# Transposes of the next block in the banks of the product with v, and the first scores in one run

## The chip, the core and the metric

The kernel runs on one core of a Trainium2 chip. The metric is the device time of one execution in microseconds (us). Times within a profile are counted from the start of its span. The engines are called as the profile calls them: PE (TensorE's matmuls) and PEld (its weight loads), DVE (VectorE), ACT (ScalarE), POOL (GpSimd), SP (SyncE, which issues most DMAs).

## What is computed

One transformer layer in float32 over 4 x 2048 tokens of width 512: a layer norm, attention with 16 heads of width 32, and a mixture of 8 experts of which each token takes 2.

```python
x = x + attention(layernorm(x), Wq, bq, Wk, bk, Wv, bv, Wo, bo)
x = x + experts(layernorm(x), Wg, We)      # softmax gate, top 2 of 8, We: 8 x 512 x 512
```

By the reference's index order the heads of one token attend to one another: the scores are a 16 x 16 matrix per token, and the result, heads x tokens x 32, is reshaped to tokens x 512 without a transpose back. What matters for the change is which matrix products follow each other.

## The kernel before, in words

The first stage (`mixing_stage`) goes over 16 blocks of 512 tokens (`NB`); the second (`experts_stage`) over tiles of 128 gathered rows per expert. Each engine has a program of its own, written out by hand in the order in which it runs; the engines meet at semaphores alone. In the first stage PE's program for block b (`iteration`) weaves three things: the attention of block b, the projections to q, k and v of the next block p = b + 1, and the routing of the block before, r = b - 1.

All fp32 products with weights are made of three matmuls of rounded parts (`PRODUCTS`): each activation chunk is split in an upper part (ACT's `split_chunk`, a rounding copy out of PSUM, semaphore `xT_hi`) and a low part (DVE's `split_chunk`, the difference, semaphore `xT_lo`).

PSUM has eight banks here, two to each tile: `sc` (scores), `pv` (product with v), `pr` (projections), `gp` (transposes and the output projection).

The head of block b on PE, as it is before the change:

- half of the first scores of block b, `scores(b, 0, 0, 4)`: 32 matmuls into `sc`. They wait for q and k of the block, for the routing of two blocks before, and for the softmax to have read `sc`.
- `transpose_chunk(p, 0)` and `(p, 1)`: 4 transposes each, into the two banks of `gp`. From block 2 on each waits for DVE's addition (`added`) that reads the same bank after the last output projection of the block before. The first also waits for the normalised rows (`ln1`).
- the other half of the first scores.
- `transpose_chunk(p, 2)` and `(p, 3)` into the same two banks; each waits for the low half of the chunk that was there (`xT_lo`).
- `project(p, 0, 4)`: four output chunks of 12 matmuls each; the first waits chunk by chunk for the low halves.

Ahead of the head stands `project_out(b - 1, 1)`, the output projection of the second half of the block before, which waits for `a_lo`, the low half of the attention output, and writes both banks of `gp`. Later in the block come the second scores (`scores(b, 1, 0, 8)`, 64 matmuls in one run), directly followed by `transpose2(r, 0)` to `(r, 3)`, 16 transposes for the routing of the block before, in four banks (`pv` and `gp`), and `project(p, 4, 6)`.

On DVE the head is: two additions (`add(r, 1, 0)`, `add(r, 1, 1)`), a statistic, the low halves of chunks 0 and 1, a statistic and the variances, the low halves of chunks 2 and 3, then the maxima and the differences of the first scores. On ACT: the four upper halves, then a root. SP loads the rows of the block after next into `xin` when all four chunks of p are transposed (`tp_ready`).

Ahead of block 0 PE transposes chunks 0 to 3 of block 0 (the third and fourth wait for the low halves of the first two) and makes its 12 projections. In the same stretch ACT rounds the weights of q (in four pieces), k and v, then evacuates the projections.

Of the kernel before, what the change touches and what calls it, by code (L numbers as in the profile page):

```python
# [26 lines left out]
F32 = mybir.dt.float32  # L27
# [3 lines left out]
ALU = mybir.AluOpType  # L31
# [3 lines left out]
P = 128  # L35
# [5 lines left out]
C = E // P  # L41
BLK = 512
NB = TOK // BLK
TPB = BLK // P
HPC = P // D
OCT = P // H
NA, NC = 4, 4
NG, NU = 2, 2
# [210 lines left out]
def mixing_stage(nc, block, sem, sb, mem, x, wqkvT, bqkv, woT, bo, wg, we, identity, consts, first, late, qkv, xs, marks, out):  # L259
# [8 lines left out]
    w_split, xT, xin, outs, kdi, diag = mem.w_split, mem.xT, mem.xin, mem.outs, mem.kdi, mem.diag  # L268
    qst, vst, v4, wts, wtsT, a_split = mem.qst, mem.vst, mem.v4, mem.wts, mem.wtsT, mem.a_split
    wo, x2, xn2, xT2, ident, bias, wgp, cst = mem.wo, mem.x2, mem.xn2, mem.xT2, mem.ident, mem.bias, mem.wgp, mem.cst  # L270
# [26 lines left out]
    sc, pv, pr, gp = mem.sc, mem.pv, mem.pr, mem.gp  # L297
# [10 lines left out]

    pv_banks = [pv[:, OCT // 2 * i:OCT // 2 * (i + 1)].rearrange("p t c w -> p (t c w)") for i in range(2)]

    def t2_bank(r, c):
        if isinstance(r, int) and r >= NB - 2:
            return gp[:, 0 if r == NB - 1 else c % 2, :]
        return pv_banks[c] if c < 2 else gp[:, c % 2, :]
# [26 lines left out]
    xT_hi = sem("xT_hi")  # L341
    xT_lo = sem("xT_lo")
# [16 lines left out]
    a_lo = sem("a_lo")  # L359
# [3 lines left out]
    added = sem("added")  # L363
# [24 lines left out]
    def known(b):  # L388
        return isinstance(b, int)
# [155 lines left out]
    def _(act):  # L545
# [7 lines left out]

        def split_chunk(p, c):
            act.wait_ge(tp_ready, p * C + c + 1)
            nc.scalar.copy(xT[:, 0, c, :], gp[:, c % 2, :]).then_inc(xT_hi, 1)  # L556

        def evacuate(p, o):
            if not (known(p) and p == 0 and o < SLOTS):
# [57 lines left out]
        def iteration(b, projects, routes, normalises):  # L617
# [4 lines left out]
            if projects:  # L622
                for c in range(C):
                    split_chunk(p, c)
# [70 lines left out]
        for c in range(C):  # L695
            split_chunk(0, c)
# [74 lines left out]
    def _(dve):  # L771
# [21 lines left out]
        def split_chunk(p, c):  # L793
            dve.wait_ge(xT_hi, p * C + c + 1)
            dve.tensor_tensor(
                xT[:, 1, c, :], gp[:, c % 2, :], xT[:, 0, c, :].bitcast(F32), ALU.subtract).then_inc(xT_lo, 1)

        def maxima(b, u):
            dve.wait_ge(sc_ready, b * NU + u + 1)
# [440 lines left out]
    @block.tensor  # L1240
    def _(pe):
        def transpose_chunk(p, c):
            if c >= 2:
                pe.wait_ge(xT_lo, p * C + c - 1)
            elif not (known(p) and p < 2):
                pe.wait_ge(added, (p - 2) * TPB + 2 + c + 1)
            for t in range(TPB):
                if c == 0:
                    pe.wait_ge(ln1, p * LN_STEPS + LN_STEPS - TPB + t + 1)
                mm = pe.transpose(gp[:, c % 2, t * P:(t + 1) * P], xin[:, t, c * P:(c + 1) * P], ident[:, :])  # L1250
            mm.then_inc(tp_ready, 1)

        def project(p, first, last):
# [19 lines left out]
        def scores(b, u, first, last):  # L1273
            if u == 0 and first == 0:
                pe.wait_ge(q_in, b * (16 * NA) + 16 * NA)
                pe.wait_ge(k_in, b * (16 * NA) + 16 * NA)
                if not (known(b) and b < 2):
                    pe.wait_ge(pl, (b - 1) * P_STEPS)
            if first == 0 and not (known(b) and b == 0 and u == 0):
                pe.wait_ge(shift_done, b * NU + u)  # L1280
            for t in range(first, last):
                for c in range(NC):
                    token = u * (NC * OCT) + c * OCT + t
                    mm = pe.matmul(  # L1284
                        sc[c * W:(c + 1) * W, t * NA:(t + 1) * NA, :],
                        qst[:, :, :].rearrange("p h (g o) -> p o (h g)", g=NG)[:, token, :],
                        kdi[:, :, :, :].rearrange("p a h (o g) -> p o (a h) g", g=NG)[:, token],
                        start=True, stop=True)
            if last == OCT:
                mm.then_inc(sc_ready, 1)  # L1290

        def times_v(b, u):
            pe.wait_ge(v4_done, b * NU + u + 1)
            pe.wait_ge(diag_act, b * NU + u + 1)
            if known(b) and b == NB - 1 and u == 1:
                pe.wait_ge(diag_dve, 1)
            pe.wait_ge(diag_pool, b * NU + u + 1)
            if not (known(b) and b == 0 and u == 0):
                pe.wait_ge(a_lo, b * NU + u)
            if u == 0 and not (known(b) and (b == 0 or b == NB - 1)):  # L1300
                pe.wait_ge(xT2_done, (b - 1) * C + 2)
            for t in range(OCT):
                for a in range(NA):
                    mm = pe.matmul(pv[a * D:(a + 1) * D, t, :, :], v4[:, a, t, :], diag[:, t * NA + a, :, :],  # L1304
                                   start=True, stop=True)
            mm.then_inc(pv_ready, 1)
# [18 lines left out]
        def transpose2(r, c):  # L1325
            last = known(r) and r == NB - 1
            if last and c >= 1:
                pe.wait_ge(xT2_done, r * C + c)
            elif last:
                pe.wait_ge(added, NB * TPB)  # L1330
            elif not (known(r) and r == NB - 2):
                if c == 0:
                    pe.wait_ge(a_lo, (r + 1) * NU)
                    pe.wait_ge(xT_lo, (r + 2) * C + C)
            elif c >= 2:
                pe.wait_ge(xT2_done, r * C + c - 1)
            else:
                pe.wait_ge(added, r * TPB + 2 + c + 1)
            for t in range(TPB):
                if c == 0:  # L1340
                    pe.wait_ge(ln2, r * LN_STEPS + LN_STEPS - TPB + t + 1)
                mm = pe.transpose(  # L1342
                    t2_bank(r, c)[:, t * P:(t + 1) * P], xn2[:, t, c * P:(c + 1) * P], ident[:, :])
            mm.then_inc(t2_ready, 1)

        def logits(b, r, c):
            lg, _ = gate_banks(r)
            if c == 0:
                if known(r) and r == NB - 1:
                    pe.wait_ge(added, NB * TPB)  # L1350
                elif known(r) and r == NB - 2:
                    pe.wait_ge(out_done, NB * OUTS)
                else:
                    pe.wait_ge(shift_done, b * NU + NU)
                if not (known(r) and r == 0):
                    pe.wait_ge(pl, r * P_STEPS)
            pe.wait_ge(xT2_done, r * C + c + 1)
            for q in range(P // 32):
                on = slice(32 * q, 32 * q + 32)
                mm = pe.matmul(lg[on, :], wgp[:, c, :], xT2[:, c % 2, :, on], start=(c == 0), stop=(c == C - 1))  # L1360
            mm.then_inc(lg_ready, 1)
# [14 lines left out]
        def iteration(b, projects, routes, normalises):  # L1376
            r, p = b - 1, b + 1
            if known(b) and b == NB - 1:
                scores(b, 0, 0, OCT)
                scores(b, 1, 0, OCT)  # L1380
                for c in range(C):
                    transpose2(r, c)
                    if c % 2 == 1:
                        logits(b, r, c - 1)
                        logits(b, r, c)
                times_v(b, 0)
                project_out(b, 0)
                count_chosen(r)
                times_v(b, 1)
                project_out(b, 1)  # L1390
                return
            attends = not (known(b) and b == NB)
            if attends:
                scores(b, 0, 0, OCT // 2)
            if projects:
                transpose_chunk(p, 0)
                transpose_chunk(p, 1)
            if attends:
                scores(b, 0, OCT // 2, OCT)
            if projects:  # L1400
                transpose_chunk(p, 2)
                transpose_chunk(p, 3)
                project(p, 0, 4)
            if attends:
                scores(b, 1, 0, OCT)
            if routes:
                for c in range(C):
                    transpose2(r, c)
            if projects:
                project(p, 4, 6)  # L1410
            if routes:
                logits(b, r, 0)
                logits(b, r, 1)
            if attends:
                times_v(b, 0)
            if routes:
                logits(b, r, 2)
                logits(b, r, 3)
            if projects:
                project(p, 6, 8)  # L1420
            if attends:
                project_out(b, 0)
            if projects:
                project(p, 8, 9)
            if routes:
                count_chosen(r)
            if attends:
                times_v(b, 1)
            if projects:
                project(p, 9, OUTS)  # L1430
            if attends:
                project_out(b, 1)
# [298 lines left out]
```

## Time and profile before

| | us |
|---|---|
| median of 3 runs (lowest, highest) | 1403.61 (1402.75, 1405.29) |
| the profiled execution | 1403.33 |
| its span | 1401.5 |
| PE busy | 1360.1 (97%) |
| DVE, ACT, POOL busy | 891.9 (64%), 555.6 (40%), 480.8 (34%) |

The first stage takes the first 950 us or so of the span, the experts the rest. A PE record is longer than the distance to the next one, since matmuls are pipelined: where the text speaks of a run of matmuls, its start and its length from the timeline are meant, and the next run may start before the record of the last one ends.

### The profile page before, as it was taken

Reading aid. Unit: us, or ns where it says so; the run is one execution under the profiler, and the core shown is the slowest. Engines: PE = TensorE matmul, PEld = TensorE weight load, DVE = VectorE, ACT = ScalarE, POOL = GpSimd, SP = SyncE. Lnnn points to the kernel's source line nnn. Section 1 sums busy time; section 2 is a strip of 40 time slices with the busy share of each in tenths; the row PEclk is TensorE's granted clock in tenths of the full one; section 3 lists DMA queues with packets and bytes.
Section 4 is the critical chain, followed back from the end, with each engine's and each line's share of the span. In section 5 each row is a group of like instructions: output and inputs, shape, how many; then the busy total and the mean of one; then the engine's idle time right before and its main releaser. Section 6 shows DMA issues by size and latency. Waiting matters only on the chain.

```text
span 1401.5 us, 31191 instructions
## 1 busy us (share of the span) xinstructions
PE 1360.1 (97%) x10480; PEld 1120.0 (80%) x10481; DVE 891.9 (64%) x2237; ACT 555.6 (40%) x967; POOL 480.8 (34%) x338
## 2 busy tenths in 40 slices
PE   6999999999999999999999999969999999999996
PEld 5888888888888888888888888757788888888885
DVE  5558676585675766767658575587687555555553
ACT  4436355364553644545536355342232111111110
POOL 3012232322322233222232232334475444444443
PEclk9999999999999999999999999989999999999998
DMA  6866766769687676676675766749898888888886
GB/s 224 226 164 175 234 180 213 212 196 271 199 239 217 187 241 202 190 227 166 220 219 172 232 192 178 223 150 294 216 284 173 171 170 162 168 165 160 167 168 79
DMA packets 208025, 277.62 MB, mean 198 GB/s; under 512 B 16416, under 2 KB 115104, under 8 KB 205088
## 3 DMA queue, kind: packets, MB, share of 16 engines
q1 hardware_dynamic: 178096, 206.52, 51.7%
q0 software_dynamic: 29808, 69.49, 22.8%
q8 instruction: 77, 1.26, 0.4%
q14 instruction: 44, 0.36, 0.1%
HBM read 133.01 MB, written 142.93 MB: 197 GB/s over the span
## 4 chain that ended last, share of the span: by engine, by line
PE 90%; DMA 2%; DVE 2%; issue 2%; SPq 1%; ACT 1%; POOL 1%; POOLq 0%; DVEq 0%
PE p_pr L1268 37%; PE p_sc L1661 16%; PE p_gp L1320 11%; PE p_pr L1661 8%; PE p_sc L1284 5%; PE p_pv L1304 4%; PE p_pv L1640 3%; PE p_gp L1250 3%; DMA s_ex_x<-xs_scratch 2%; PE p_pr L1640 1%; PE p_pv L1342 1%; PE p_sc L1360 1%; PE p_gp L1342 1%; POOL xs_scratch L739 1%; SPq L1495 0%
## 5 line engine op out<-in xcount | busy, mean ns | idle before, releaser
L1268 PE MATMUL p_pr<-s_xT,s_w_split 128*128 128x512 f32 x2304 | 544.1, 393 | 0.3 <-ACT s_outs L567 0.3
L1268 PEld LDWEIGHTS p_pr<-s_xT,s_w_split 128*128 128x128 f32 x2304 | 428.9, 188 | 94.3 <-issue 6.1
L1541 POOL DMA_INDIRECT out<-s_ex_y,s_row_of x135 | 215.4, 1596 | 216.7 <-issue 115.1
L1661 PE MATMUL p_sc<-s_w_hi,s_ex_xT 128*128 x720 | 246.9, 404 | 0.4 <-DVE s_w_lo L1087 0.3
L721 POOL TENSOR_TENSOR s_wts<-s_wts,s_total 128x1024 f32<-128x1024 f32 x32 | 75.6, 2364 | 438.5 <-DVE s_total L821 438.5
L739 POOL DMA_INDIRECT xs_scratch<-s_xn,s_slot x128 | 128.7, 1006 | 194.3 <-DVE s_slot L955 156.5
L1320 PE MATMUL p_gp<-s_wo,s_a_split 128*128 128x512 f32 x744 | 173.8, 389 | 2.5 <-DVE s_a_split L844 2.5
L1320 PEld LDWEIGHTS p_gp<-s_wo,s_a_split 128*128 128x128 f32 x744 | 139.6, 188 | 31.9 <-DVE s_a_split L844 2.9
L1661 PEld LDWEIGHTS p_sc<-s_w_hi,s_ex_xT 128*128 128x128 f32 x720 | 135.7, 189 | 27.8 <-issue 1.2
L1560 ACT CAST s_ex_xT<-p_pv 128x512 fp32r<-128x512 f32 x90 | 52.8, 587 | 227.0 <-PE p_pv L1640 227.0
L1661 PE MATMUL p_sc<-s_w_lo,s_ex_xT 128*128 x360 | 140.9, 391 | 0.0
L854 DVE TENSOR_TENSOR s_x<-p_gp,s_x 128x512 f32<-128x512 f32 x62 | 42.2, 682 | 141.3 <-PE p_gp L1320 141.2
L1661 PE MATMUL p_pr<-s_w_hi,s_ex_xT 128*128 x360 | 123.2, 403 | 0.3 <-issue 0.3
L1597 DVE TENSOR_SCALAR s_ex_y<-p_sc,s_weight 128x512 f32<-128x512 f32 x90 | 67.5, 750 | 83.9 <-PE p_sc L1661 81.6
L576 ACT ACTIVATE s_outs<-p_pr,s_bias 128x256 f32<-128x256 f32 x128 | 53.7, 471 | 155.9 <-PE p_pr L1268 155.9
L591 ACT COPY s_diag<-s_wtsT 32x1024 f32<-32x1024 f32 x95 | 99.3, 1046 | 5.9 <-DVE s_wtsT L830 4.8
L567 ACT ACTIVATE s_outs<-p_pr,s_bias 128x128 f32<-128x128 f32 x256 | 72.9, 368 | 71.6 <-PE p_pr L1268 71.6
L1661 PEld LDWEIGHTS p_pr<-s_w_hi,s_ex_xT 128*128 128x128 f32 x360 | 67.7, 188 | 13.8 <-issue 0.5
L556 ACT CAST s_xT<-p_gp 128x512 fp32r<-128x512 f32 x64 | 35.9, 591 | 105.9 <-PE p_gp L1250 105.9
L1661 PEld LDWEIGHTS p_sc<-s_w_lo,s_ex_xT 128*128 128x128 f32 x360 | 68.1, 189 | 11.7
L1284 PE MATMUL p_sc<-s_kdi,s_q 128*32 128x128 f32 x2048 | 70.9, 279 | 2.8 <-DVE s_wts L809 2.8
L1284 PEld LDWEIGHTS p_sc<-s_kdi,s_q 128*32 128x32 f32 x2048 | 59.6, 138 | 16.5 <-issue 13.4
(184 smaller groups left out, 1740.9 us busy)
## 6 DMA issues: line engine op xcount, KB each, us to landing
s_ex_x<-xs_scratch SPq DMA_DIRECT2D x135, 260.0 KB, 3.3
s_xin<-x SPq DMA_DIRECT2D x16, 1024.0 KB, 6.2
q_scratch<-s_outs SPq DMA_DIRECT2D x64, 256.0 KB, 6.2
s_q<-q_scratch SPq DMA_DIRECT2D x64, 256.0 KB, 4.7
k_scratch<-s_outs SPq DMA_DIRECT2D x64, 256.0 KB, 5.1
s_kdi<-k_scratch SPq DMA_DIRECT2D x64, 256.0 KB
v_scratch<-s_outs SPq DMA_DIRECT2D x64, 256.0 KB, 3.5
s_v<-v_scratch SPq DMA_DIRECT2D x64, 256.0 KB, 4.6
```

The source lines that it names most:

```text
L567: ins = nc.scalar.activation(to[:, g, u], frm[:, g, u], ACT.Identity, bias=bias[:, o:o + 1])
L591: op = nc.scalar.copy(diag[on, :, c, :], wtsT[on])
L721: pool.tensor_tensor(wts[:, :, :, :], wts[:, :, :, :], total[:, :, :].unsqueeze(2).broadcast_to([P, PAIRS, H, NG]), ALU.mult).then_inc(wts ...
L739: pool.indirect_dma_start(xs, bass.IndirectOffsetOnAxis(slot[:, t, k:k + 1], 0), xn2[:, t, :], None).then_inc(listed, 16)
L1268: mm = pe.matmul(pr[:, o % 2, :], w_split[:, sp_, w, c, f:f + P], xT[:, mp, c, :], start=(n == 0), stop=(n == 3 * C - 1))
L1284: mm = pe.matmul(sc[c * W:(c + 1) * W, t * NA:(t + 1) * NA, :], qst[:, :, :].rearrange("p h (g o) -> p o (h g)", g=NG)[:, token, :], kdi[: ...
L1304: mm = pe.matmul(pv[a * D:(a + 1) * D, t, :, :], v4[:, a, t, :], diag[:, t * NA + a, :, :], start=True, stop=True)
L1320: mm = pe.matmul(mem.sc_banks[tau] if last else gp[:, tau, :], a_split[:, s_, c, 8 * tau:8 * tau + 8, :].rearrange("p h m -> p (h m)"), wo ...
L1541: pool.indirect_dma_start(out, bass.IndirectOffsetOnAxis(row_of[:, r:r + 1].bitcast(U32), 0), yout[:, r % Y_RING, :], None, compute_op=ALU ...
L1597: dve.tensor_scalar(yout[:, w, :], fo[r % PR_RING], weight[:, w:w + 1], None, ALU.mult).then_inc(y_done, 1)
L1640: mm = pe.transpose(tp[r % PR_RING][:, c, :], xin[:, r % X_RING, c * P:(c + 1) * P], ident[:, :])
L1661: mm = pe.matmul(fo[r % PR_RING], xT[:, r % PR_RING, s_, c, :], w.rearrange("p e m -> p (e m)"), start=(k == 0), stop=(k == 3 * C - 1))
```

## The change

`t_bank` gives chunks 0 and 1 of a block's transposes the two banks of `pv`, and chunks 2 and 3 those of `gp`. ACT and DVE read the chunks from there. PE's head becomes: transposes 0 and 1, all 64 first scores in one run, transposes 2 and 3, projections. From block p = 2 on, transposes 0 wait for `a_lo` of the block before (the product with v has been read), transposes 2 and 3 each for the addition that reads its bank; no transpose waits for a low half any more. Blocks p = 0 and 1 have no such waits: block 0's 16 transposes go into four banks.

```diff
+    def t_bank(c):
+        return pv_banks[c] if c < 2 else gp[:, c % 2, :]
...
         def split_chunk(p, c):
             act.wait_ge(tp_ready, p * C + c + 1)
-            nc.scalar.copy(xT[:, 0, c, :], gp[:, c % 2, :]).then_inc(xT_hi, 1)
+            nc.scalar.copy(xT[:, 0, c, :], t_bank(c)).then_inc(xT_hi, 1)
...
             dve.tensor_tensor(
-                xT[:, 1, c, :], gp[:, c % 2, :], xT[:, 0, c, :].bitcast(F32), ALU.subtract).then_inc(xT_lo, 1)
+                xT[:, 1, c, :], t_bank(c), xT[:, 0, c, :].bitcast(F32), ALU.subtract).then_inc(xT_lo, 1)
...
         def transpose_chunk(p, c):
-            if c >= 2:
-                pe.wait_ge(xT_lo, p * C + c - 1)
-            elif not (known(p) and p < 2):
-                pe.wait_ge(added, (p - 2) * TPB + 2 + c + 1)
+            if not (known(p) and p < 2):
+                if c >= 2:
+                    pe.wait_ge(added, (p - 2) * TPB + c + 1)
+                elif c == 0:
+                    pe.wait_ge(a_lo, (p - 1) * NU)
             for t in range(TPB):
                 if c == 0:
                     pe.wait_ge(ln1, p * LN_STEPS + LN_STEPS - TPB + t + 1)
-                mm = pe.transpose(gp[:, c % 2, t * P:(t + 1) * P], xin[:, t, c * P:(c + 1) * P], ident[:, :])
+                mm = pe.transpose(t_bank(c)[:, t * P:(t + 1) * P], xin[:, t, c * P:(c + 1) * P], ident[:, :])
             mm.then_inc(tp_ready, 1)
...
             attends = not (known(b) and b == NB)
-            if attends:
-                scores(b, 0, 0, OCT // 2)
             if projects:
                 transpose_chunk(p, 0)
                 transpose_chunk(p, 1)
             if attends:
-                scores(b, 0, OCT // 2, OCT)
+                scores(b, 0, 0, OCT)
             if projects:
                 transpose_chunk(p, 2)
                 transpose_chunk(p, 3)
```

## Rows read from the trace of the kernel before

**Rows 1.** The first page: PE's share of the span, granted clock in 40 slices.
```profile
PE 1360.1 (97%) x10480; PEld 1120.0 (80%) x10481; DVE 891.9 (64%) x2237; ACT 555.6 (40%) x967; POOL 480.8 (34%) x338
...
PEclk9999999999999999999999999989999999999998
```

**Rows 2.** Line 1250 (transposes): idle time before it (us, times) until.
```profile
  DVE s_xT L795: 4.3, 18
  DVE s_x L854: 2.4, 14
```

**Rows 3.** Timeline (start, length in us), DVE and ACT at block 5's head.
```profile
322.83 1.92 DVE L790 TENSOR_SCALAR s_xin<-s_xin,s_ln_mv,s_ln_rstd 128x512 f32<-128x512 f32 x4
...
333.51 0.69 DVE L854 TENSOR_TENSOR s_x<-p_gp,s_x 128x512 f32<-128x512 f32 x1 [2.03 <-PE p_gp L1320]
...
335.75 1.29 DVE L795 TENSOR_TENSOR s_xT<-p_gp,s_xT 128x512 fp32r<-128x512 f32 x2 [0.95 <-ACT s_xT L556]
...
337.23 1.15 ACT L556 CAST s_xT<-p_gp 128x512 fp32r<-128x512 f32 x2 [1.01 <-PE p_gp L1250]
...
337.97 1.25 DVE L795 TENSOR_TENSOR s_xT<-p_gp,s_xT 128x512 fp32r<-128x512 f32 x2
...
340.46 1.23 DVE L809 TENSOR_TENSOR s_wts<-p_sc,s_mx 128x1024 f32<-128x1024 f32 x1
```

**Rows 4.** Timeline of PE, block 5's head and its second scores.
```profile
327.80 5.60 PE L1320 MATMUL p_gp<-s_wo,s_a_split 128*128 128x512 f32 x24
333.33 1.18 PE L1284 MATMUL p_sc<-s_kdi,s_q 128*32 128x128 f32 x32
334.44 1.09 PE L1250 MATMUL p_gp<-s_ident,s_xin 128*128 128x128 f32 x8
335.46 1.14 PE L1284 MATMUL p_sc<-s_kdi,s_q 128*32 128x128 f32 x32
336.54 1.22 PE L1250 MATMUL p_gp<-s_ident,s_xin 128*128 128x128 f32 x8
337.51 1.40 PE L1268 MATMUL p_pr<-s_xT,s_w_split 128*128 128x512 f32 x5
...
348.60 2.12 PE L1284 MATMUL p_sc<-s_kdi,s_q 128*32 128x128 f32 x64
350.65 1.09 PE L1342 MATMUL p_pv<-s_ident,s_xn 128*128 128x128 f32 x8
351.58 1.04 PE L1342 MATMUL p_gp<-s_ident,s_xn 128*128 128x128 f32 x8
352.37 0.95 PE L1268 MATMUL p_pr<-s_xT,s_w_split 128*128 128x512 f32 x3
```

**Rows 5.** Timeline of PE, the last such head, block 14.
```profile
848.13 1.18 PE L1284 MATMUL p_sc<-s_kdi,s_q 128*32 128x128 f32 x32
...
852.31 1.40 PE L1268 MATMUL p_pr<-s_xT,s_w_split 128*128 128x512 f32 x5
```

**Rows 6.** Timeline of PE, experts' stage: matmuls, then transposes.
```profile
1003.02 0.39 PE L1661 MATMUL p_sc<-s_w_hi,s_ex_xT 128*128 x1
1003.25 0.60 PE L1640 MATMUL p_pv<-s_ident,s_ex_x 128*128 128x128 f32 x4
```

**Rows 7.** Page, groups (busy us, mean ns | idle): output projection's weight loads.
```profile
L1320 PEld LDWEIGHTS p_gp<-s_wo,s_a_split 128*128 128x128 f32 x744 | 139.6, 188 | 31.9 <-DVE s_a_split L844 2.9
```

**Rows 8.** Timeline ahead of block 0: SP's queue, PE and ACT.
```profile
6.96 0.43 SPq L530 DMA_DIRECT2D s_raw_v<-wqkvT  x1
...
13.62 1.97 PE L1250 MATMUL p_gp<-s_ident,s_xin 128*128 128x128 f32 x8 [0.55 <-DVE s_xT L795]
...
19.49 1.92 ACT L686 CAST s_w_split<-s_raw_v 128x2048 fp32r<-128x2048 f32 x1
...
22.59 1.62 PE L1268 MATMUL p_pr<-s_xT,s_w_split 128*128 128x512 f32 x6 [0.28 <-ACT s_outs L567]
```

**Rows 9.** DMA issues in the first 24 us: KB, us to landing.
```profile
s_raw_v<-wqkvT SPq DMA_DIRECT2D x1, 1024.0 KB, 12.5
```

## The prediction
> **What bounds the kernel now.** I read the first page first: TensorE (PE) is busy for 97% of the span, at full granted clock but for slice 27 and the last [rows 1]. So a time saved in the 15 blocks that both attend and project (blocks 0 to 14) comes from PE's own order of work or not at all. Next I read what the transposes, the line that the change edits, are said to wait for [rows 2]: the additions of the block before (2.4 us, 14 times, so 0.17 each) and the low halves of the chunks (4.3 us, 18 times). These names need care: the pause of 0.17 us is put down to an addition that is over by then. DVE's second addition ends at 333.51 + 0.69 = 334.20 [rows 3], the transposes start at 334.44 [rows 4]. So I looked at what else stands there.
>
> That is the timeline of PE at the head of one block, here block 5 [rows 4]: the last output projection (24 matmuls, ends 333.40), half of the first scores, 8 transposes, the other half, 8 transposes, the input projection from 337.51. From the first score to the first projection: 4.18 us. The last such head is the same, 848.13 to 852.31 [rows 5], and nine blocks lie between their starts: 57.20 us each. The same head can be measured in another composition in the same block [rows 4]: the second scores in one run of 64, then 16 transposes in four banks, then the projection, 348.60 to 352.37: 3.77 us for the same number of instructions of the same forms. The reader is to see the forms: scores are 128\*32, transposes and projections 128\*128. Where the form stays, the next run starts well before the record of the last one ends: transposes before projection 337.76 - 337.51 = 0.25, and in the experts' stage 128x512 matmuls before transposes 1003.41 - 1003.25 = 0.16 [rows 6]. Where it changes, it starts only 0.05 to 0.07 before that end: 333.40 against 333.33, 334.51 against 334.44, 335.53 against 335.46, 336.60 against 336.54 [rows 4]. The old head has four such changes, the head of the second scores two. Besides, the old second pair of transposes lasts 1.22 where the pair that waits for nothing lasts 1.09 [rows 4]: 0.13 us is the wait of chunk 3 for the low half of chunk 1. That one is a true wait on a bank.
>
> **The change, part by part.** *The head.* New order: output projection, transposes 0 and 1 (now in banks of the product with v), 64 scores, transposes 2 and 3 (in the two old banks), projection. From rows: the output projection ends 333.40; transposes of the same form start 0.16 earlier, 333.24 [rows 6]; a run of 8 with no change ahead lasts 1.04 (the second run of 8 at 351.58 [rows 4]), to 334.28; scores start 0.07 before that, 334.21, and last 2.12 as one run [rows 4], to 336.33; transposes start 0.06 before, 336.27, and last 1.09, to 337.36; the projection starts 0.25 before that, 337.11. Before: 337.51. Saved: 0.40 us per block, of which 0.13 is the bank wait and 0.27 two changes of form. Fifteen blocks: 6.0 us. Block 0 is reckoned like the others.
>
> *Where a rule speaks against this.* Row first: the weight loads of the output projection take 188 ns each [rows 7], while its 24 matmuls take 5.60 us in all, 0.23 each [rows 4]; so loads run under matmuls in flight, though both use all 128 rows. The Trainium skill ("TensorE: Matmul & The Clock Gate", Part 3, "What overlaps and what doesn't") says that a weight load overlaps a matmul in flight only when its row group differs; by that the first transposes would not start under the last matmul and the saving would be nearer to rival 1 below. This case's rows disagree with it.
>
> *New and dropped waits.* Transposes 0 and 1 no longer wait for the additions; from block 2 on they wait for the low half of the last attention output of the block before. The output projection right ahead of them on PE waits for the same count, so this is met and costs nothing. They still wait for the normalised rows, done at 322.83 + 1.92 = 324.75 [rows 3], 8 us before. All later work of PE queues behind these waits; the cover is those 8 us. Transposes 2 and 3 take over the wait for the additions: over at 334.20, needed at 336.27, cover 2.1 us; each microsecond past that would cost 15 us in all. The first scores start 0.9 us later than now; who waits for them is DVE's maxima, which stand behind the four low halves in DVE's order anyway.
>
> *What is late next.* The projection needs the low halves of chunks 2 and 3. ACT's copies of a pair start 0.69 after its transposes and take 1.15 [rows 3, 4]: new 336.96 to 338.11. The first low half can start when the first copy is done, 336.96 + 0.59 = 337.55, where 0.59 is half of the pair's time; each takes 0.65: done 338.20 and 338.84 (1.25 for the pair [rows 3]). DVE itself is free a little sooner: today it is idle for 0.95 us ahead of the first pair of low halves at 335.75 [rows 3], with the work between the pairs right behind; the first pair's copies now come 1.20 us earlier (333.24 against 334.44), so that idle time goes, and the second pair could start at 337.97 - 0.95 = 337.02. Cover on DVE 0.53. The projection reaches chunk 2 after 6 matmuls: 337.11 + 0.10 + 6 x 0.23 = 338.59, chunk 3 at 339.28 (the first matmul of a run takes some 0.10 longer: five start within 1.40 - 0.39 = 1.01 [rows 4]). Cover 0.39 and 0.44; today it is the same (low halves done by about 338.6 and 339.22, needed 338.99 and 339.68). So the earlier start of the projection stays. The softmax behind it: DVE's low halves move 0.38 forward, PE 0.40, so its covers stay within 0.1 us; the shortest I found are several us (the differences are done at 341.69, the second scores, which wait for them, start at 348.60 [rows 3, 4]). SP's load of the next rows waits for the last transpose and is moved ahead with PE; POOL is not passed by any moved step.
>
> *Block 0's transposes in four banks.* No wait for low halves between chunks; PE is idle for 0.55 us ahead of the second 8 transposes, at 13.62 [rows 8]; with the overlap that runs of one form show (about 0.2) these can come up to 0.77 earlier. But the next thing that holds PE is the third projection at 22.59, released by ACT's evacuation [rows 8], and ACT first copies the weights of v, which it begins at 19.49. Their load was issued at 6.96 [rows 8] and took 12.5 us [rows 9], to 19.46. So the copy starts when the load lands, whatever went before. Between 0 and 0.77 us; I take 0, since the landing row is the nearest. PE waits some 1 us there instead.
>
> Sum: 6.0 us off the profiled execution's 1403.33 gives 1397.3. The median of the runs shown is 0.28 above the profiled execution, so 1397.6.
>
> **Rivals.**
> 1. *The output projection runs into the transposes no better than into the scores*: the transposes start 0.07, not 0.16, before its end, 0.09 lost per block. For it: no row shows this very pair. Against: the same form behind 128x512 matmuls in the experts' stage [rows 6]. 15 x 0.31 = 4.7 us: 1398.9.
> 2. *Only the bank wait goes.* The Trainium skill ("Perfetto Trace Analysis", "Optimization Strategy") reads a gap that returns in every round on the engine that should be saturated as a sign that buffers are short; by it the banks are the gain and the order of the scores is none. As a mechanism here: the changes of form cost nothing that fewer of them gives back, so 15 x 0.13 = 1.9 us: 1401.7. Against: the second scores' head, 0.41 shorter with the same work [rows 4].
> 3. *DVE becomes the bound of the head* and it is slower: two low halves now meet the statistics right behind the additions, and if the second pair's low halves come more than 0.39 us later than reckoned, the projection waits. It is slower than before from 0.39 + 0.40 = 0.79 us on; at 1.0 us late, 15 x 0.21 = 3.2 us slower: 1406.8. For it: the cover is that small. Against: nothing is added to DVE's work.
> 4. *The gain is given back between the blocks and the experts*, where PE waits and the clock dips (slice 27 [rows 1]): that stretch starts from events that move with PE, so I expect it only to scatter by about 1 us. All given back but 1 us: 1402.5.
> 5. *Block 0 gains its 0.77 too*: 1396.8.
> That the change does not do what it says I exclude: no wait that stays is met late today.
>
> **How the numbers follow.** Forecast 0.72; rival 1 0.10; rival 2 0.05; rival 3 0.04; rival 4 0.05; rival 5 0.04. What can be told from no change is about 0.2%, 2.8 us: faster means under 1400.8. Forecast and rivals 1 and 5 are faster (0.86), rivals 2 and 4 are the same (0.10), rival 3 slower (0.04). The range goes from rival 5 less 1 us of scatter, 1395.7, to rival 1 and 1.6 us of scatter, 1400.6 (three runs of the kernel before lay 2.5 us apart); it leaves out rivals 2 to 4, 0.14.
>
> **What would show it.** In the timeline of PE a head of 8 transposes, 64 scores in one run of about 2.12 us, 8 transposes of 1.09; 3.87 us from the first transpose to the projection; heads 56.8 us apart instead of 57.2; no pause put down to low halves at the projection. Transposes that start 0.07 before the end of the output projection would show rival 1, an unshortened head but for 0.13 rival 2, a pause in the first projection rival 3, heads 56.8 apart and the end unmoved rival 4, the third projection of block 0 before 22.5 rival 5. The forecast is wrong above all if the merged scores do not run as the second scores do.

## The result and the profile after

The changed kernel takes 1397.09 us (median of 5 runs, 1395.66 to 1398.15), the kernel before 1403.61: ratio 0.995, 95% interval 0.994 to 0.9961, so 7.0 us faster with 5.5 to 8.4 as the interval (the two medians lie 6.5 apart). The forecast was 6.0 us and 1397.6. The profiled execution of the change took 1398.15, its span is 1396.4.

The page of the changed kernel, the rows that answer to [rows 1]:

```profile
PE 1354.5 (97%) x10480; PEld 1123.8 (80%) x10481; DVE 892.1 (64%) x2237; ACT 555.6 (40%) x967; POOL 481.4 (34%) x338
...
PEclk9999999999999999999999999988999999999999
```

PE is as full as before, with as many instructions, and 5.6 us less busy. The line of the transposes, idle time before it (us, times) until, answers to [rows 2]:

```profile
  issue: 12.4, 16
  DVE s_xin L793: 11.2, 4
```

Additions and low halves have left the list. What is left of the pauses in the heads has no semaphore to its name: "issue" (a wait for nothing that the profile shows) stood for 2 pauses of 10.3 us in all before and stands for 16 of 12.4 now. The 14 new ones last 0.15 us each and stand ahead of the second pair of transposes, behind the scores, where the form changes. The timeline of PE at block 5's head, which answers to [rows 4]:

```profile
325.46 5.61 PE L1324 MATMUL p_gp<-s_wo,s_a_split 128*128 128x512 f32 x24
330.91 1.03 PE L1254 MATMUL p_pv<-s_ident,s_xin 128*128 128x128 f32 x8
331.87 2.12 PE L1288 MATMUL p_sc<-s_kdi,s_q 128*32 128x128 f32 x64
333.92 1.09 PE L1254 MATMUL p_gp<-s_ident,s_xin 128*128 128x128 f32 x8
334.77 1.40 PE L1272 MATMUL p_pr<-s_xT,s_w_split 128*128 128x512 f32 x5
```

From the first transpose to the projection 334.77 - 330.91 = 3.86 us, where 3.87 was forecast. The transposes start 331.07 - 330.91 = 0.16 before the end of the output projection, as behind the experts' matmuls [rows 6]; the two changes of form show as 0.07 each. The last head, the counterpart of [rows 5]:

```profile
842.05 1.03 PE L1254 MATMUL p_pv<-s_ident,s_xin 128*128 128x128 f32 x8
...
845.91 1.40 PE L1272 MATMUL p_pr<-s_xT,s_w_split 128*128 128x512 f32 x5
```

Nine blocks lie between: (845.91 - 334.77) / 9 = 56.79 us each, 0.41 less than the 57.20 of before; forecast 0.40. The projection behind it runs on without a pause, as a longer row of block 14's shows below (31 matmuls). DVE and ACT at block 5's head, the counterpart of [rows 3]:

```profile
331.18 0.69 DVE L857 TENSOR_TENSOR s_x<-p_gp,s_x 128x512 f32<-128x512 f32 x1 [2.03 <-PE p_gp L1324]
332.39 1.27 DVE L798 TENSOR_TENSOR s_xT<-p_pv,s_xT 128x512 fp32r<-128x512 f32 x2
334.61 1.07 ACT L559 CAST s_xT<-p_gp 128x512 fp32r<-128x512 f32 x2 [1.96 <-PE p_gp L1254]
335.23 1.29 DVE L798 TENSOR_TENSOR s_xT<-p_gp,s_xT 128x512 fp32r<-128x512 f32 x2 [0.56 <-ACT s_xT L559]
```

The idle time has moved as reckoned: none is left ahead of the first pair of low halves, 0.56 us (forecast 0.53) stand ahead of the second, which waits for ACT's copy and not for DVE. Ahead of block 0 (rows of PE and ACT that answer to [rows 8]):

```profile
19.37 1.90 ACT L689 CAST s_w_split<-s_raw_v 128x2048 fp32r<-128x2048 f32 x1 [0.98 <-DMA s_raw_v<-wqkvT]
...
22.45 1.84 PE L1272 MATMUL p_pr<-s_xT,s_w_split 128*128 128x512 f32 x7 [2.62 <-ACT s_outs L570]
```

ACT now waits for the load of the weights of v, and PE behind it; the third projection is 0.14 us earlier than before.

In the profiled executions 6.40 us are gained by the last head's projection (852.31 against 845.91), but only 1403.33 - 1398.15 = 5.18 at the end. The stretch between the blocks and the experts is longer in the profile of the change. Two more profiles of the kernel before were taken to see whether that is the change (runs e8 and e9).

> The kernel before once more, for its profile alone. The stretch from block 14's first projection to the first matmul of the experts took 99.75 us in its first profile and 101.91 in that of the change, so that 6.4 us gained in the blocks became 5.2 in the profiled executions. If that stretch only scatters (rival 4 in the small), it takes about 100.5 to 102 here; if the change itself makes it longer, it stays near 99.75. The blocks stay 57.20 us each, and the weights of v land between 18.5 and 19.5.

> As the run before it, a third profile of the kernel before, to have a spread of that stretch: about 99.7 to 102 us.

The rows of the timelines, first the kernel before in its second profile (e8), then the change: the projection of block 14's head, and the first matmul of the experts.

```profile
852.35 0.94 PE L1268 MATMUL p_pr<-s_xT,s_w_split 128*128 128x512 f32 x3
...
954.57 0.79 PE L1661 MATMUL p_sc<-s_w_hi,s_ex_xT 128*128 x1 [0.66 <-issue]
```

```profile
845.91 7.30 PE L1272 MATMUL p_pr<-s_xT,s_w_split 128*128 128x512 f32 x31
...
947.82 0.79 PE L1663 MATMUL p_sc<-s_w_hi,s_ex_xT 128*128 x1 [0.62 <-DVE s_x L857]
```

102.22 us in e8 and 101.74 in e9 for the kernel before, 101.91 for the change, 100.84 in a second profile of the change (e7). In e1 to e6, the experiments below, it took 100.57 to 101.62. So that stretch scatters by up to 2.5 us from one execution to the next, and the first profile of the kernel before had the shortest of all (99.75). The gain of the blocks is not given back.

### The profile page after: what moved, and what is told of

It reads as the page before. It is cut to its first block, busy times and chain, and to the rows that moved or that the text cites. A ratio compares the mean times of both kernels' runs of the same rounds, so it can differ in the third digit from the quotient of the medians.

```text
span 1396.4 us, 31192 instructions
## 1 busy us (share of the span) xinstructions
PE 1354.5 (97%) x10480; PEld 1123.8 (80%) x10481; DVE 892.1 (64%) x2237; ACT 555.6 (40%) x967; POOL 481.4 (34%) x338
## 4 chain that ended last, share of the span: by engine, by line
PE 93%; DMA 2%; issue 2%; DVE 1%; POOL 1%; ACT 0%; SPq 0%; POOLq 0%; DVEq 0%
PE p_pr L1272 37%; PE p_sc L1663 18%; PE p_gp L1324 12%; PE p_pr L1663 9%; PE p_sc L1288 4%; PE p_pv L1308 4%; PE p_pv L1642 3%; PE p_pr L1642 1%; PE p_gp L1254 1%; PE p_pv L1346 1%; PE p_sc L1364 1%; PE p_gp L1346 1%; PE p_pv L1254 1%; DMA s_raw_v<-wqkvT 1%; POOL xs_scratch L742 1%
## 5 line engine op out<-in xcount | busy, mean ns | idle before, releaser
L572 ACT ACTIVATE s_outs<-p_pr,s_bias 128x512 f32<-128x512 f32 x64 | 44.1, 688 | 72.3 <-PE p_pr L1272 69.9
L1663 PE MATMUL p_pr<-s_w_lo,s_ex_xT 128*128 x180 | 70.4, 391 | 0.0
```

What stands on the lines that cost most here:

```text
L1663: mm = pe.matmul(fo[r % PR_RING], xT[:, r % PR_RING, s_, c, :], w.rearrange("p e m -> p (e m)"), start=(k == 0), stop=(k == 3 * C - 1))
```

## The experiments

The theory: 0.40 us per block, of which 0.13 is the wait for a bank and 0.27 two changes between the two forms of matmul; the scores between the transposes also cover the low halves. The rivals: only the bank counts, or only the order counts, or changes of form cost nothing. Each edit is shown against the changed kernel. Runs e1 to e4 share the runs of the kernel before on one chip (1404.42 us), e5 to e7 on another (1404.58); the times are medians, of 11 runs in e1, e2 and e4 and of 5 in the others. e1, e3 and e4 keep the four banks of block 0, e2 does not; by what e5 and e7 show, that can be up to 0.8 us of their times.

**e1: the banks without the order.**

```diff
+            if attends:
+                scores(b, 0, 0, OCT // 2)
             if projects:
                 transpose_chunk(p, 0)
                 transpose_chunk(p, 1)
             if attends:
-                scores(b, 0, 0, OCT)
+                scores(b, 0, OCT // 2, OCT)
```

> The banks and waits of the change with the order of before: half of the scores, transposes 0 and 1 into the banks of the product with v, the other half, transposes 2 and 3. Theory (0.13 us of a block are the bank wait, 0.27 two changes of form): only the 0.13 goes, 15 x 0.13 = 1.9 us under the kernel before, about 1401.7 against 1403.6; in the trace the second 8 transposes last 1.09 instead of 1.22 and the head from the first score to the projection 4.05 instead of 4.18. Rival (the banks are all of the gain): as fast as the change, about 1397.1.

Measured: 1401.93 us, ratio 0.9982 (0.9973 to 0.9991), 2.5 us faster than before (1.3 to 3.8 by the interval). PE's timeline at block 5:

```profile
332.16 1.18 PE L1288 MATMUL p_sc<-s_kdi,s_q 128*32 128x128 f32 x32
333.27 1.09 PE L1254 MATMUL p_pv<-s_ident,s_xin 128*128 128x128 f32 x8
334.29 1.14 PE L1288 MATMUL p_sc<-s_kdi,s_q 128*32 128x128 f32 x32
335.36 1.09 PE L1254 MATMUL p_gp<-s_ident,s_xin 128*128 128x128 f32 x8
336.21 0.47 PE L1272 MATMUL p_pr<-s_xT,s_w_split 128*128 128x512 f32 x1
```

The second pair lasts 1.09 instead of 1.22, the head 336.21 - 332.16 = 4.05 instead of 4.18. The bank wait is 0.13 of the 0.40, as reckoned; the rival that the banks are the whole gain (7 us) falls.

**e2: the order without the banks.** The change, with `t_bank` always in `gp` and the waits of before.

```diff
     def t_bank(c):
-        return pv_banks[c] if c < 2 else gp[:, c % 2, :]
+        return gp[:, c % 2, :]
...
-            if not (known(p) and p < 2):
-                if c >= 2:
-                    pe.wait_ge(added, (p - 2) * TPB + c + 1)
-                elif c == 0:
-                    pe.wait_ge(a_lo, (p - 1) * NU)
+            if c >= 2:
+                pe.wait_ge(xT_lo, p * C + c - 1)
+            elif not (known(p) and p < 2):
+                pe.wait_ge(added, (p - 2) * TPB + 2 + c + 1)
```

> The order of the change with the two banks and the waits of before: transposes 0 and 1 wait for the additions that read these banks, transposes 2 and 3 for the low halves. Theory: two changes of form go (0.27) and the 64 scores hide the low halves of chunks 0 and 1 (0.13), but the second addition ends 0.80 us after the output projection, where transpose 1 would like to start 0.28 after it: PE waits some 0.6 us ahead of transpose 1. Net 0.2 us a block slower than before, 3 us, about 1406.8. Rival (the order alone is the gain, the banks are needless): about 1397.1 to 1399.

Measured: 1407.19 us, ratio 1.0022 (1.0012 to 1.0031), 2.8 us slower than before. PE's timeline at block 5:

```profile
328.17 5.61 PE L1323 MATMUL p_gp<-s_wo,s_a_split 128*128 128x512 f32 x24
333.61 0.60 PE L1253 MATMUL p_gp<-s_ident,s_xin 128*128 128x128 f32 x4
334.63 0.66 PE L1253 MATMUL p_gp<-s_ident,s_xin 128*128 128x128 f32 x4 [0.42 <-DVE s_x L857]
335.22 2.12 PE L1287 MATMUL p_sc<-s_kdi,s_q 128*32 128x128 f32 x64
```

Transpose 1 waits for the second addition: the pair takes 334.63 + 0.66 - 333.61 = 1.68 instead of 1.03. So the order alone loses; the banks are what lets the transposes stand ahead of the scores. In the order of before the first half of the scores covered that addition.

**e3: four banks, all scores first.**

```diff
-            if projects:
-                transpose_chunk(p, 0)
-                transpose_chunk(p, 1)
             if attends:
                 scores(b, 0, 0, OCT)
             if projects:
-                transpose_chunk(p, 2)
-                transpose_chunk(p, 3)
+                for c in range(C):
+                    transpose_chunk(p, c)
                 project(p, 0, 4)
```

> Four banks, but all 64 scores first and then 16 transposes in one run: as many changes of form as in the change (two), no wait ahead of any transpose. If changes of form and bank waits were all that counts, 3.77 us from the first score to the projection as in the second scores, about 1397.5. Theory: the scores between the transposes also cover the low halves; here ACT's copies (0.5 us apart) and DVE's low halves with a statistic and the variances between them come after the transposes, and the projection waits about 0.3 us ahead of chunk 0 and 0.7 ahead of chunk 2. So 1.0 us a block is lost against the change, 15 us: about 1412, slower than before.

Measured: 1413.75 us, ratio 1.0074 (1.006 to 1.0088), 9.3 us slower than before. The timeline of PE, then of DVE, at block 5:

```profile
337.66 1.09 PE L1254 MATMUL p_pv<-s_ident,s_xin 128*128 128x128 f32 x8
338.59 1.04 PE L1254 MATMUL p_gp<-s_ident,s_xin 128*128 128x128 f32 x8
339.81 1.60 PE L1272 MATMUL p_pr<-s_xT,s_w_split 128*128 128x512 f32 x6 [0.18 <-DVE s_xT L798]
341.90 9.84 PE L1272 MATMUL p_pr<-s_xT,s_w_split 128*128 128x512 f32 x42 [0.49 <-DVE s_xT L798]
```

```profile
338.97 1.29 DVE L798 TENSOR_TENSOR s_xT<-p_pv,s_xT 128x512 fp32r<-128x512 f32 x2 [1.89 <-ACT s_xT L559]
340.18 0.68 DVE L868 BATCH_NORM_STATS2 s_ln_stats<-s_x 128x6 f32<-128x512 f32 x1
340.89 0.38 DVE L876 BATCH_NORM_AGGREGATE s_ln_mv<-s_ln_stats 128x2 f32<-128x6 f32 x4
341.19 1.25 DVE L798 TENSOR_TENSOR s_xT<-p_gp,s_xT 128x512 fp32r<-128x512 f32 x2
```

The transposes take no wait and the forms change as seldom as in the change, but now the projection stops twice: ahead of chunk 0, and after six matmuls ahead of chunk 2, whose low half DVE begins only at 341.19, behind a statistic and the variances. This order brings about rival 3's mechanism: with the low halves late, fewer changes of form and no bank wait end slower than before. In the change DVE has 0.56 us to spare at that place.

**e4: two more changes of form.**

```diff
             if attends:
-                scores(b, 0, 0, OCT)
+                scores(b, 0, 0, OCT // 2)
             if projects:
                 transpose_chunk(p, 2)
+            if attends:
+                scores(b, 0, OCT // 2, OCT)
+            if projects:
                 transpose_chunk(p, 3)
```

> The change with two more changes of form in each head: transposes 0 and 1, half of the scores, transpose 2, the other half, transpose 3, projection; the same instructions and the same waits. Theory (two changes of form cost 0.27 us): 15 x 0.27 = 4 us over the change, about 1401.1; the head from the first transpose to the projection 4.1 us instead of 3.87. Rival (changes of form cost nothing): as the change, 1397.1.

Measured: 1402.2 us, ratio 0.9983 (0.9974 to 0.9992). PE's timeline at block 5:

```profile
332.10 1.03 PE L1254 MATMUL p_pv<-s_ident,s_xin 128*128 128x128 f32 x8
333.06 1.17 PE L1288 MATMUL p_sc<-s_kdi,s_q 128*32 128x128 f32 x32
334.17 0.66 PE L1254 MATMUL p_gp<-s_ident,s_xin 128*128 128x128 f32 x4
334.75 1.15 PE L1288 MATMUL p_sc<-s_kdi,s_q 128*32 128x128 f32 x32
335.83 0.66 PE L1254 MATMUL p_gp<-s_ident,s_xin 128*128 128x128 f32 x4
336.25 0.48 PE L1272 MATMUL p_pr<-s_xT,s_w_split 128*128 128x512 f32 x1
```

336.25 - 332.10 = 4.15 us against 3.86 in the change, with the same instructions, banks and waits: 0.29 for two changes of form. That is the price in isolation; 15 x 0.29 = 4.4 us of the gain go, and the time shows it (2.2 us under before, where the change was 7.0 under on the other chip).

**e5 to e7: block 0.** e5 is the change with block 0's transposes in two banks and their old waits, e7 the change itself. e6 lets ACT evacuate two projections ahead of the weights of v:

```diff
-        for w in range(1, 3):
-            upper_weight(w)
+        upper_weight(1)
         act.wait_ge(bias_in, 16)
+        evacuate(0, 0)
+        evacuate(0, 1)
+        upper_weight(2)
         for o in range(OUTS):
-            evacuate(0, o)
+            if o >= 2:
+                evacuate(0, o)
```

> The change, but block 0's 16 transposes in two banks with the waits of before. Theory (the third projection of block 0 waits for ACT, and ACT for the load of the weights of v): the third projection starts at the same time after that load lands, about 3.1 us, and the time is that of the change, 1397.1 within 1 us; only the idle time of PE ahead of it shrinks from 2.6 us to about 0.3. Rival (the four banks bring block 0's 0.77 us): 0.8 us over the change, and the third projection 0.8 us later.

> The change, and ACT evacuates the first two projections of block 0 before it rounds the weights of v, so that the third projection no longer stands behind their load. Theory: the 2.6 us that PE waits there go; the third projection starts at about 19.7 instead of 22.45, block 0's head 2.6 us earlier, and all behind it follows: about 1394.5. Rival (something else of the start, such as the load of k or of the next rows, holds block 0): block 0's head moves by less than 1 us and the time stays near 1397.

> The changed kernel itself, on the same chip as the two kernels above, to compare them with it: 1397.1 within 1.5 us.

Measured: e5 1397.58, e7 1397.56, e6 1395.4 us; ratios to before 0.9951 (0.9938 to 0.9965), 0.9956 (0.9942 to 0.997) and 0.9939 (0.9925 to 0.9952). The times of e5 and e7 are alike, but their traces are not. ACT and PE ahead of block 0, first e5, then e7:

```profile
17.66 1.91 ACT L689 CAST s_w_split<-s_raw_qk 128x2048 fp32r<-128x2048 f32 x1
19.47 1.91 ACT L689 CAST s_w_split<-s_raw_v 128x2048 fp32r<-128x2048 f32 x1
...
22.55 1.62 PE L1274 MATMUL p_pr<-s_xT,s_w_split 128*128 128x512 f32 x6 [0.65 <-ACT s_outs L570]
```

```profile
16.89 1.91 ACT L689 CAST s_w_split<-s_raw_qk 128x2048 fp32r<-128x2048 f32 x1
18.71 1.91 ACT L689 CAST s_w_split<-s_raw_v 128x2048 fp32r<-128x2048 f32 x1
...
21.80 2.53 PE L1272 MATMUL p_pr<-s_xT,s_w_split 128*128 128x512 f32 x10 [0.80 <-ACT s_outs L570]
```

Neither copy of the weights of v waits for its load: each begins when ACT is done with those of k. In e7 the third projection is 0.75 us earlier than in e5, which is what e5's rival said of the trace, and the lead lasts: the projection of the last head starts at 846.02 in e5 and at 845.26 in e7. So the four banks do bring block 0's 0.77 us in an execution in which the load lands in time, and 0.1 in the profiled one of the result, in which ACT waited. The other profiles agree. With two banks (before, e2, e5, e8, e9) ACT never waits for this load, and the third projection starts at 22.50 to 22.67. With four and ACT's old order (the change, e1, e3, e4, e7) it starts at 21.75 to 22.45, and in all but e7 ACT waits for the load and the third projection starts 3.11 us behind its landing. That the copy need not start at the landing, the kernel before shows in its second profile (e8): the issue, the copies and the time to landing.

```profile
7.08 0.43 SPq L530 DMA_DIRECT2D s_raw_v<-wqkvT  x1
...
17.78 1.91 ACT L686 CAST s_w_split<-s_raw_qk 128x2048 fp32r<-128x2048 f32 x1
19.59 1.90 ACT L686 CAST s_w_split<-s_raw_v 128x2048 fp32r<-128x2048 f32 x1
```

```profile
s_raw_v<-wqkvT SPq DMA_DIRECT2D x1, 1024.0 KB, 11.2
```

There the load landed at 7.08 + 11.2 = 18.3, and the copy still began at 19.59. In the times 0.75 us can't be seen against the scatter of the runs (e7's five lie 2.6 us apart).

e6 takes ACT's work on v out of PE's way. PE's timeline:

```profile
14.38 9.83 PE L1275 MATMUL p_pr<-s_xT,s_w_split 128*128 128x512 f32 x41
...
51.25 2.09 PE L1275 MATMUL p_pr<-s_xT,s_w_split 128*128 128x512 f32 x8
```

The first projections run on with no pause shown ahead of the third, which starts at 20.2 (19.7 was expected), and block 0's head comes 1.7 us before that of e7 (its projection starts at 52.96) and 2.4 before that of the profiled change (53.61); 2.6 was expected. The median is 2.2 us under e7's, and its five runs (1394.99 to 1396.26) all lie under those of e7 (1396.73 to 1399.35). It is the fastest version here.

## Why the prediction was right, and where it was not

*The bound.* PE's own order of work, at 97% of the span: right. From block 5's projection to block 14's a block takes 57.08, 57.47, 57.98 and 57.10 us in e1 to e4, against 57.20 before; 15 times the difference (-1.7, +4.0, +11.7, -1.5) lies within the interval of each run's time, in both directions.

*The head.* Forecast 0.40 us a block, measured 0.41; the parts 0.13 (e1: 0.13) and 0.27 (e4: 0.29). The composition that the forecast rested on, the second scores with their 16 transposes, had the price in it already. The Trainium skill ("TensorEngine Tiling (Array Packing)", "Key Properties") says that a change of tiling mode drains TensorE. The trace agrees in that e4's two more changes of form cost 0.29 us in each block; that the cost is a drain, no row shows directly.

*Rival 1* and the rule on weight loads: the transposes start 0.16 us before the end of the output projection's record, not 0.07; this pair of lines runs on as the experts' pair does. Their first weight load starts at 330.68, 0.23 us ahead of them and under the last matmuls of the output projection, so by this trace too the rule does not hold for this pair.

*Rival 2*: e1 gains what it says, and it is a third of the gain. *Rival 3*: not in the change (0.56 us of DVE's time are free there), but real, as e3 shows. *Rival 4*: that stretch took 99.75 to 102.22 us in three profiles of the kernel before and 100.84 and 101.91 in two of the change. *Rival 5*: its sign, a third projection of block 0 before 22.5, was there (22.45, and 21.80 in e7), and the time, 1397.1, lies between its 1396.8 and the forecast's 1397.6; the time alone can't choose between them, the traces of e5 and e7 speak for it.

*Block 0*: this step failed. It said that the copy of the weights of v starts when the load lands, whatever went before, from one row in which the landing (19.46) and the start (19.49) lay side by side. In that profile ACT's own chain ended at the same time, with the copy of k:

```profile
17.66 1.90 ACT L686 CAST s_w_split<-s_raw_qk 128x2048 fp32r<-128x2048 f32 x1
```

The copy of v starts 1.83 us behind the start of that of k here and 1.81 behind it in e5 and e8, where the load had landed at 18.9 and 18.3. So before the change ACT's own work held the third projection; with four banks that work is done sooner, until the load is what holds it. The term was sized at 0; it is between 0.1 and 0.8 us, by the landing of that execution. PE's wait there was said to be some 1 us and was 2.6 in the profiled change and 0.8 in e7: the first 24 matmuls of the projections took 5.70 us from 14.13 on in the one and 6.53 in the other, where they had taken 7.07. That they vary is no effect of the change: in e8 and e9 they took 5.87 and 6.63.

*The sum.* 6.0 us forecast, 6.5 by the medians (7.0 by the ratio). 15 x 0.41 = 6.1; block 0 can give the rest, up to 0.8, but in the times no run separates that from the scatter of the ends. That the forecast came within 0.5 us with block 0 at nothing is in part luck: the five runs of the result lie 2.5 us apart. By their own terms rival 4's time is 1402.6 and the low end of the range 1395.8, 0.1 us above what the prediction has; nothing hangs on it.

## What to carry to other kernels

On a full PE, look at which forms of matmul stand next to each other: a run that is cut in two for a dependency pays for every change of form, here 0.14 us, and another place in the same trace often shows the uncut order with its price. Before such runs are merged, ask what the cut was hiding: here it hid an addition (e2) and the low halves (e3), and only free banks let one order do both. Where a wait ends at the same moment as the engine's own work, one row doesn't tell which of them holds; a second execution, in which one of them moves, does.

## What was not expected of the hardware

The load of the weights of v (1 MB) took 11.2 to 12.5 us from issue to landing in executions of the same start, and where ACT waits for it, block 0 moves with it: the projection of its head starts at 53.61 in the profiled change and 0.65 us sooner in e7. And the first 24 matmuls of the projections took 5.70 and 6.53 us in two executions of the change and 7.07, 5.87 and 6.63 in three of the kernel before: PE came to its faster pace (0.23 us a matmul instead of 0.43) at different times after the start, in either kernel; no run here tells why.
